# Attention on one Trainium2 core: the multiplication of the exponentials by the reciprocal of their sum, on GpSimd instead of the vector engine

## The chip, the core and the metric

The kernel runs as one launch on one core of a Trainium2 chip. The core has a matrix engine (TensorE; PE in the profile, its weight loads PEld), a vector engine (VectorE, DVE), a scalar engine (ScalarE, ACT), GpSimd (POOL) and a queue engine (SyncE, SP). They run side by side, each in its own program order, and wait for one another by semaphores. The metric is device time in microseconds (us); lower is better.

## The reference

The program is one attention layer followed by one mixture-of-experts layer. The change lies in the attention, for 4 sequences of 1024 rows, 512 columns and 16 heads of 128:

```python
q = rope(rmsnorm(x @ wq)); latent = x @ w_kv_down
k = rmsnorm(concat(rope(latent @ w_k_rope), latent @ w_k_nope)); v = latent @ wv
scores = einsum('bhqd,bhkd->bhqk', q, k) / sqrt(128)
scores = where(causal, scores, lowest)
attn = softmax(scores, axis=-1)          # exp(s - max) times 1 / sum of the exponentials
out = einsum('bhqk,bhkd->bhqd', attn, v).reshape(b, s, 16 * 128) @ wo
```

## The kernel before

The launch prepares split weights, runs the attention from about 0.1 to 2.8 ms of the span, and spends the rest on the experts. Every matrix product is done as three products of parts (`mm3`, lines 43 to 45: high by high, high by low, low by high), so most results are evicted twice: ScalarE writes a high part and the vector engine the low part.

The attention is 4 batches of 8 rounds, 32 rounds in all; a round does one pair of heads. A round has 8 *heads steps* (`kind == "head"`: project 128 rows of q and k, take their squares and rotary products, transpose them) and 16 *softmax steps* `u`. Step `u` works on tile `u`: 128 rows of one head. Its width, in columns of the score matrix, is (t + 1) * 128 because of the causal mask: 128, 256, 128, 256, 384, 512, 384, 512, 640, 768, 640, 768, 896, 1024, 896, 1024 for tiles 0 to 15. The last heads steps of a round fall into softmax steps 0 to 2, and the first seven of the next round into softmax steps 16 to 22. No scheduler orders the work: every engine runs the same list of steps (`plan`, `rounds`) and the code's order within a step is its order on that engine. What one tile goes through:

- TensorE, step u - 1 (`scores`): the scores of tile u into PSUM.
- The vector engine, step u (`maxima`): row maxima `at_row_max` (L578) and `at_shift` (L581).
- ScalarE, step u (`exponentials`): `at_probs` = exp (L462), three buffers, with the row sum.
- The vector engine, step u + 1 (`normalise`), behind the maxima of tile u + 1: the reciprocal `at_row_inv` (L590), two columns used in turn, and the product `at_probs` times `at_row_inv` (L592), in place.
- TensorE, step u + 2 (`turn_probs`, first in its step): transposes `at_turn` (L753), one per 128 columns, two buffers.
- ScalarE and the vector engine, step u + 2: the high part `at_pT_hi` (L410), ahead of that step's exponentials on ScalarE, and the low part `at_pT_lo` (L491), behind that step's reciprocal on the vector engine.
- TensorE, every second step (`value_products`): `at_pv`, then its eviction to `at_oT_hi` (ScalarE, L410, behind the exponentials) and `at_oT_lo` (vector engine, L491, last in the step), and two steps in four an output product (`outputs`), added by the vector engine (L615).

GpSimd's only work in a round is, for each heads step, `at_sums_eps` (L397) and `at_rstd` (L402, a power), for which it waits on ScalarE's squares. The helper `wait_apart` (L53, L54) puts a wait on a one-column addition of its own, ahead of the instruction that needs it.

Of the kernel before, what the change touches and what calls it, by code (L numbers as in the profile page):

```python
# [6 lines left out]
ALU = mybir.AluOpType  # L7
ACT = mybir.ActivationFunctionType
AXIS_X = mybir.AxisListType.X
F32 = mybir.dt.float32  # L10
# [5 lines left out]
P = 128  # L16
# [33 lines left out]
def wait_apart(eng, scratch, column, sem, value):  # L50


    eng.wait_ge(sem, value)  # L53
    eng.tensor_tensor(scratch[:, column:column + 1], scratch[:, 0:1], scratch[:, 0:1], ALU.add)  # L54
# [89 lines left out]
def attention(nc, x, w_kv_down, q_norm_rows, k_norm_col, cos, sin, w_hi_dram, w_lo_dram, x2_dram):  # L144
# [4 lines left out]
    STEPS = 2 * TB  # L149
# [5 lines left out]
    def step_of(u):  # L155
        group = u // GQ
        return group // 2, group % 2, GQ * (group // 2) + u % GQ
# [43 lines left out]
    with ExitStack() as ctx:  # L201
        def sb(name, shape, dt):
            return ctx.enter_context(nc.sbuf_tensor(name, shape, dt))
# [4 lines left out]
        def sem(name):  # L208
            return ctx.enter_context(nc.semaphore(name))
# [3 lines left out]
        mask_b = sb("at_mask_b", [P, P], BF16)  # L213
        minus_half = sb("at_minus_half", [P, TB], F32)
        scratch = sb("at_scratch", [P, 2], F32)
        ln_eps = sb("at_ln_eps", [P, TB], F32)
        att_eps = sb("at_att_eps", [P, 4], F32)
        cos_t = sb("at_cos", [P, TB, RQ], F32)
# [39 lines left out]
        row_inv = sb("at_row_inv", [P, 2], F32)  # L258
        probs = sb("at_probs", [P, 3, S], F32)
# [10 lines left out]
        consts_loaded, consts_made = sem("at_consts_loaded"), sem("at_consts_made")  # L270
# [14 lines left out]
        max_ready, shift_ready, exp_done, inv_ready, probs_ready = (  # L285
            sem("at_max"), sem("at_shift_ready"), sem("at_exp"), sem("at_inv"), sem("at_probs_ready"))
# [15 lines left out]
        def rounds(eng, b, step):  # L302


            def one_pass(p, first_head, with_next):
                for kind, n, ahead in plan(first_head, with_next):
                    step(kind, n, b * PAIRS + p + ahead, round_ring(b, p + ahead), round_turns(b, p + ahead))

            for i in range(AHEAD):
                step("head", i, b * PAIRS, round_ring(b, 0), round_turns(b, 0))  # L310
            with eng.Fori(0, PAIRS - 1) as p:
                one_pass(p, AHEAD, True)
            one_pass(PAIRS - 1, AHEAD, False)
# [56 lines left out]
        @block.gpsimd  # L370
        def _(pool):
            nc.gpsimd.memset(ident[:], 0.0).then_inc(consts_made, 1)
            nc.gpsimd.memset(ident_b[:], 0.0).then_inc(consts_made, 1)
            nc.gpsimd.memset(mask_b[:], 0.0).then_inc(consts_made, 1)
            nc.gpsimd.memset(minus_half[:], -0.5).then_inc(consts_made, 1)
            nc.gpsimd.memset(ln_eps[:], LN_EPS).then_inc(consts_made, 1)
            nc.gpsimd.memset(att_eps[:], ATT_EPS * DK).then_inc(consts_made, 1)
            pool.wait_ge(consts_made, 6)
            for m in (ident, ident_b):
                nc.gpsimd.affine_select(out=m[:], in_=m[:], compare_op=ALU.not_equal, fill=1.0, base=0,  # L380
                                        pattern=[[-1, P]], channel_multiplier=1).then_inc(consts_made, 1)
            nc.gpsimd.affine_select(out=mask_b[:], in_=mask_b[:], compare_op=ALU.is_ge, fill=MASKED, base=0,
                                    pattern=[[-1, P]], channel_multiplier=1).then_inc(consts_made, 1)
            pool.wait_ge(consts_loaded, 16 * 5)
            with pool.Fori(0, B) as b:
                pool.wait_ge(ln_aggr, b * TB + TB)
                nc.gpsimd.tensor_tensor(ln_var[:], mean_var[:, :, 1:2].rearrange("p t o -> p (t o)"),
                                        ln_eps[:], ALU.add).then_inc(ln_var_added, 1)
                pool.wait_ge(ln_var_added, b + 1)
                nc.gpsimd.tensor_tensor(ln_rstd[:], ln_var[:], minus_half[:], ALU.pow) \  # L390
                  .then_inc(ln_rstd_ready, 1)

                def step(kind, i, r, ring0, turns0):

                    if kind == "head" and i < TB:
                        pool.wait_ge(summed, r * TB + i + 1)
                        nc.gpsimd.tensor_tensor(sums_eps[:, i, :], sums[:, i, :], att_eps[:], ALU.add) \  # L397
                            .then_inc(eps_added, 1)
                        if i == 0:
                            pool.wait_ge(exp_done, r * STEPS)  # L400
                        pool.wait_ge(eps_added, r * TB + i + 1)
                        nc.gpsimd.tensor_tensor(rstd[:, i, :], sums_eps[:, i, :], minus_half[:, 0:4],  # L402
                                                ALU.pow).then_inc(rstd_ready, 1)

                rounds(pool, b, step)

# [82 lines left out]
        def _(dve):  # L489
# [9 lines left out]
            with dve.Fori(0, B) as b:  # L499
# [7 lines left out]
                for t in range(TB + 1):  # L507
# [5 lines left out]
                    if t >= 1:  # L513
                        n = t - 1
# [14 lines left out]
                def step(kind, u, r, ring0, turns0):  # L529
                    if kind == "head":  # L530
                        if 1 <= u <= TB:
                            n = u - 1
# [28 lines left out]
                        if u >= 3:  # L561
                            n = u - 3
# [21 lines left out]
                    def normalise():  # L584
                        if 1 <= u <= STEPS:
                            n = u - 1
                            width = (step_of(n)[2] + 1) * P
                            one = slice(n % 2, n % 2 + 1)
                            dve.wait_ge(exp_done, r * STEPS + n + 1)
                            nc.vector.reciprocal(row_inv[:, one], row_sum[:, one]).then_inc(inv_ready, 1)  # L590
                            dve.wait_ge(inv_ready, r * STEPS + n + 1)
                            nc.vector.tensor_scalar(probs[:, n % 3, 0:width], probs[:, n % 3, 0:width],  # L592
                                                    row_inv[:, one], None, ALU.mult).then_inc(probs_ready, 1)

                    def value_lows():
                        if u - SPLIT_LAG in pv_steps:
# [28 lines left out]

        @block.tensor
        def _(pe):
            pe.wait_ge(consts_made, 9)
            pe.wait_ge(down_lo_done, 1)
            with pe.Fori(0, B) as b:  # L630
                for t in range(TB):
# [1064 lines left out]
def build_program(nc, x, attn_w, w_kv_down, q_norm_rows, k_norm_col, cos, sin, norm_rows, router_w, shared_w,  # L1696
                  w12, out):
    def dram(name, shape):
        return nc.dram_tensor("scratch_" + name, tuple(shape), F32, kind="Internal").ap()

    w_hi_dram, w_lo_dram = dram("w_hi", [PAIRS, P, WQK + WO]), dram("w_lo", [PAIRS, P, WQK + WO])
    x2_dram = dram("x2", [T, D])
    prepare_weights(nc, attn_w, w_hi_dram, w_lo_dram)
    attention(nc, x, w_kv_down, q_norm_rows, k_norm_col, cos, sin, w_hi_dram, w_lo_dram,
              x2_dram.rearrange("(b s) d -> b s d", b=B))
    feed_forward(nc, x2_dram, norm_rows, router_w, shared_w, w12,
                 out.rearrange("b s d -> (b s) d"), dram)
# [43 lines left out]
```

## Time and profile before

| what | us |
|---|---|
| median of 3 runs (lowest, highest) | 4468.04 (4465.06, 4478.99) |
| span of the profiled execution | 4502.7 |
| busy in the span: PE, DVE, ACT, POOL | 3549.1, 2780.3, 1818.2, 1104.9 |

The profiled execution has no device time of its own in the results: its span of 4502.7 us is the trace from the first to the last instruction, and the work around the span is not in it. The profile names lines of the kernel before. An engine's idle time is put down to what ended it, the *releaser*; PE's busy time includes pipelined matmuls whose ends are modelled.

### The profile page before, as it was taken

To read this page: it belongs to the slowest core of one execution; us is meant where nothing else is said; L and a number is where in the kernel's file an instruction comes from. 1 tells how busy PE (TensorE), PEld (TensorE's weight loads), DVE (VectorE), ACT (ScalarE), POOL (GpSimd) and SP (SyncE) were. 2 spreads that over 40 slices of the span, in tenths; PEclk is the share of its full clock that TensorE was granted. 3 is DMA by queue.
4 is the path that set the end of the run, shared out by engine and by line. 5 is a ranking of instruction groups with operands and counts; after the bars stand their busy time and mean duration, and the time that the engine had idled before them with its cause. 6 is when DMAs were issued, how large, how long until landed. Compare 5 with 4: busy or idle time off the path is not lost. (4 is left out here: it accounts for less than half of the span.)

```text
span 4502.7 us, 75787 instructions
## 1 busy us (share of the span) xinstructions
PE 3549.1 (79%) x21026; PEld 3007.4 (67%) x21027; DVE 2780.3 (62%) x6881; ACT 1818.2 (40%) x5403; POOL 1104.9 (25%) x1670
## 2 busy tenths in 40 slices
PE   2888888889988788888889888578838888889900
PEld 1778877777877677877678877466626666667700
DVE  3678787678777778777778786455443333333444
ACT  2455554445554455554455454223213333333200
POOL 1110100110100110100110100233334544545276
PEclk7899999889999899989899999789969999999955
DMA  8010101010000110101110100443424344443277
GB/s 303 14 42 21 41 22 47 35 42 21 30 33 34 48 42 21 37 26 43 38 42 21 38 25 29 92 56 56 52 95 144 140 144 142 160 150 126 92 228 226
DMA packets 111032, 337.29 MB, mean 75 GB/s; under 512 B 16817, under 2 KB 17201, under 8 KB 105681
## 3 DMA queue, kind: packets, MB, share of 16 engines
q1 hardware_dynamic: 51472, 191.12, 14.3%
q0 software_dynamic: 31808, 94.60, 6.7%
q10 hardware_dynamic: 27648, 50.34, 2.9%
q8 instruction: 47, 0.77, 0.1%
q14 instruction: 57, 0.46, 0.0%
HBM read 241.04 MB, written 94.96 MB: 75 GB/s over the span
## 5 line engine op out<-in xcount | busy, mean ns | idle before, releaser
L397 POOL TENSOR_TENSOR at_sums_eps<-at_sums,at_att_eps 128x4 f32<-128x4 f32 x256 | 54.1, 212 | 2066.8 <-ACT at_squares L439 2066.8
L462 ACT ACTIVATE at_probs<-at_slot,at_shift,at_rstd 128x128 f32<-128x128 f32 (+7 forms) x512 | 426.6, 833 | 279.7 <-DVE at_shift L581 273.8
L410 ACT ACTIVATE at_pT_hi<-at_turn 128x512 fp32r<-128x512 f32 (+3 forms) x768 | 350.8, 494 | 420.3 <-PE at_turn L753 418.5
L753 PE MATMUL at_turn<-at_ident,at_probs 128*128 128x128 f32 x2304 | 373.2, 290 | 159.4 <-DVE at_probs L592 153.6
L439 ACT ACTIVATE at_squares<-at_slot 128x128 f32<-128x128 f32 x1024 | 269.8, 278 | 485.3 <-PE at_slot L45 485.3
L491 DVE TENSOR_TENSOR at_pT_lo<-at_turn,at_pT_hi 128x512 fp32r<-128x512 f32 (+3 forms) x768 | 401.5, 550 | 54.6 <-ACT at_pT_hi L410 49.3
L578 DVE TENSOR_REDUCE at_row_max<-at_slot 128x1 f32<-128x128 f32 (+7 forms) x512 | 382.8, 748 | 11.0 <-PE at_slot L685 10.5
L753 PEld LDWEIGHTS at_turn<-at_ident,at_probs 128*128 128x128 f32 x2304 | 259.7, 146 | 188.9 <-issue 164.6
L43 PE MATMUL at_pv<-at_pT_hi,at_lat_hi 128*128 128x256 f32 (+1 forms) x1280 | 369.7, 289 | 3.4 <-DVE at_oT_lo L491 3.1
L44 PE MATMUL at_pv<-at_pT_lo,at_lat_hi 128*128 128x256 f32 (+1 forms) x1280 | 363.5, 284 | 0.0
L45 PE MATMUL at_pv<-at_pT_hi,at_lat_lo 128*128 128x256 f32 (+1 forms) x1280 | 362.0, 283 | 0.0
L43 PE MATMUL at_slot<-at_wqk_hi,at_xT_hi 128*128 128x256 f32 x1024 | 303.3, 296 | 60.2 <-ACT at_probs L462 53.9
L43 PE MATMUL at_slot<-at_qkT_hi 128*128 128x512 f32 (+3 forms) x768 | 317.4, 413 | 0.0
L1442 POOL TENSOR_TENSOR ex_w_lo<-ex_w_raw,ex_w_hi x31 | 210.8, 6802 | 334.5 <-ACT ex_w_hi L1495 334.5
L45 PE MATMUL at_slot<-at_wqk_hi,at_xT_lo 128*128 128x256 f32 x1024 | 291.8, 285 | 0.0
L44 PE MATMUL at_slot<-at_wqk_lo,at_xT_hi 128*128 128x256 f32 x1024 | 291.4, 285 | 0.0
L43 PE MATMUL ex_gate_up<-ex_w_hi,ex_rowsT_hi 128*128 x640 | 271.4, 424 | 20.4 <-issue 10.8
L44 PE MATMUL at_slot<-at_qkT_lo,at_qkT_hi 128*128 128x512 f32 (+3 forms) x768 | 284.0, 370 | 0.0
L1528 DVE TENSOR_TENSOR ex_inner<-ex_gate_up,ex_silu 128x256 f32<-128x256 f32 x160 | 67.9, 425 | 349.9 <-ACT ex_silu L1479 349.4
L45 PE MATMUL at_slot<-at_qkT_hi,at_qkT_lo 128*128 128x512 f32 (+3 forms) x768 | 281.9, 367 | 0.0
L592 DVE TENSOR_SCALAR at_probs<-at_probs,at_row_inv 128x128 f32<-128x128 f32 (+7 forms) x512 | 266.3, 520 | 18.2
L558 DVE TENSOR_TENSOR at_qk<-at_slot,at_q_norm 128x256 f32<-128x256 f32 x256 | 107.7, 421 | 257.8 <-ACT at_squares L439 257.4
(270 smaller groups left out, 10178.5 us busy)
## 6 DMA issues: line engine op xcount, KB each, us to landing
ex_w_raw<-in_w SPq DMA_DIRECT2D x32, 1536.0 KB, 7.4
scratch_y<-ex_y ACTq DMA_DIRECT2D x160, 256.0 KB
at_wqk_hi<-scratch_w_hi SPq DMA_DIRECT2D x32, 640.0 KB, 3.9
at_wqk_lo<-scratch_w_lo SPq DMA_DIRECT2D x32, 640.0 KB, 5.1
at_wvo_hi<-scratch_w_hi SPq DMA_DIRECT2D x32, 512.0 KB, 3.6
at_wvo_lo<-scratch_w_lo SPq DMA_DIRECT2D x32, 512.0 KB, 4.4
pw_raw<-in_attn_w SPq DMA_DIRECT2D x8, 1280.0 KB, 8.2
at_x_in<-in_x SPq DMA_DIRECT2D x4, 2048.0 KB, 10.7
```

What stands on the lines that cost most here:

```text
L43: pe.matmul(out, a, b, start=start, stop=False)
L44: pe.matmul(out, a, b_rest, start=False, stop=False)
L45: last = pe.matmul(out, a_rest, b, start=False, stop=stop)
L410: nc.scalar.activation(dst, src, ACT.Copy, **more).then_inc(signal, 1)
L439: last = nc.scalar.activation(squares[:, k, :], banks("qk", u)[:, k * DK:(k + 1) * DK], ACT.Square, accum_out=sums[:, u, k:k + 1])
L462: nc.scalar.activation(probs[:, u % 3, 0:width], banks("scores", u)[:, 0:width], ACT.Exp, bias=shift[:, u % 2:u % 2 + 1], scale=rstd[:, t, ...
L491: nc.vector.tensor_tensor(dst, src, high, ALU.subtract).then_inc(signal, 1)
L558: nc.vector.tensor_tensor(qk[:, u % 4, 0:2, :], tile[:, 0:2, :], q_norm[:].unsqueeze(1).to_broadcast([P, 2, DK]), ALU.mult) \
L578: nc.vector.tensor_reduce(row_max[:, one], banks("scores", u)[:, 0:width], AXIS_X, ALU.max).then_inc(max_ready, 1)
L592: nc.vector.tensor_scalar(probs[:, n % 3, 0:width], probs[:, n % 3, 0:width], row_inv[:, one], None, ALU.mult).then_inc(probs_ready, 1)
L753: last = nc.tensor.transpose(turn[:, w % 2, k - blocks[0], :], probs[:, (u - 2) % 3, k * P:(k + 1) * P], ident[:])
L1442: nc.gpsimd.tensor_tensor(w_lo[:, slot, :], w_raw[:, slot, :], w_hi[:, slot, :], ALU.subtract).then_inc(w_lo_done, 1)
```

## The change

The product moves from the vector engine's `normalise` to a new branch in GpSimd's step. GpSimd first runs a one-column addition that carries the wait for the reciprocal (`wait_apart`, unchanged, below), then the product, with the same operands, buffers and width. It signals the same semaphore `probs_ready`, for which TensorE waits as before. The vector engine keeps the reciprocal and, from tile 2 of a round on, waits before it for the product of two tiles earlier, because the two columns of `at_row_inv` are used in turn. The two other edits give the new scratch column its start value.

```diff
+        pool_scratch = sb("at_pool_scratch", [P, STEPS + 1], F32)
...
+            nc.gpsimd.memset(pool_scratch[:], 0.0).then_inc(consts_made, 1)
+            pool.wait_ge(consts_made, 7)
...
                         nc.gpsimd.tensor_tensor(rstd[:, i, :], sums_eps[:, i, :], minus_half[:, 0:4],
                                                 ALU.pow).then_inc(rstd_ready, 1)
+                    if kind == "softmax" and 1 <= i <= STEPS:
+                        n = i - 1
+                        width = (step_of(n)[2] + 1) * P
+                        wait_apart(pool, pool_scratch, i, inv_ready, r * STEPS + n + 1)
+                        nc.gpsimd.tensor_scalar(probs[:, n % 3, 0:width], probs[:, n % 3, 0:width],
+                                                row_inv[:, n % 2:n % 2 + 1], None, ALU.mult) \
+                            .then_inc(probs_ready, 1)
...
                     def normalise():
                         if 1 <= u <= STEPS:
                             n = u - 1
-                            width = (step_of(n)[2] + 1) * P
                             one = slice(n % 2, n % 2 + 1)
                             dve.wait_ge(exp_done, r * STEPS + n + 1)
+                            if n >= 2:
+                                dve.wait_ge(probs_ready, r * STEPS + n - 1)
                             nc.vector.reciprocal(row_inv[:, one], row_sum[:, one]).then_inc(inv_ready, 1)
-                            dve.wait_ge(inv_ready, r * STEPS + n + 1)
-                            nc.vector.tensor_scalar(probs[:, n % 3, 0:width], probs[:, n % 3, 0:width],
-                                                    row_inv[:, one], None, ALU.mult).then_inc(probs_ready, 1)
```

```python
def wait_apart(eng, scratch, column, sem, value):
    eng.wait_ge(sem, value)
    eng.tensor_tensor(scratch[:, column:column + 1], scratch[:, 0:1], scratch[:, 0:1], ALU.add)
```

On the vector engine, this is softmax step 6 before, from the maxima of tile 6 over the normalising of tile 5 to the low parts of tile 4 (`at_exp`, `at_inv` and the like in brackets are the semaphores that an instruction waits for).

```order
L577 REGISTER_ALU
L578 TENSOR_REDUCE at_row_max<-at_slot 128x1 [waits at_slot_filled]
L580 REGISTER_ALU
L581 TENSOR_SCALAR at_shift<-at_row_max,at_rstd 128x1 [waits at_max]
L590 RECIPROCAL at_row_inv<-at_row_sum 128x1 [waits at_exp]
L592 TENSOR_SCALAR at_probs<-at_probs,at_row_inv 128x512 [waits at_inv]
L608 REGISTER_ALU
L491 TENSOR_TENSOR at_pT_lo<-at_turn,at_pT_hi 128x3x128 [waits at_turn_hi]
```

The same place in the changed kernel, whose lines are numbered 9 or 10 higher:

```order
L586 REGISTER_ALU
L587 TENSOR_REDUCE at_row_max<-at_slot 128x1 [waits at_slot_filled]
L589 REGISTER_ALU
L590 TENSOR_SCALAR at_shift<-at_row_max,at_rstd 128x1 [waits at_max]
L600 RECIPROCAL at_row_inv<-at_row_sum 128x1 [waits at_probs_ready,at_exp]
L615 REGISTER_ALU
L500 TENSOR_TENSOR at_pT_lo<-at_turn,at_pT_hi 128x3x128 [waits at_turn_hi]
```

The product is gone from this queue, so the low parts follow the reciprocal directly, and the reciprocal has one wait more. The order on TensorE and ScalarE is the same in both kernels.

On GpSimd, the end of a round's softmax steps before holds only the first two heads steps of the next round:

```order
L397 TENSOR_TENSOR at_sums_eps<-at_sums,at_att_eps 128x4 [waits at_summed]
L400 REGISTER_ALU
L402 TENSOR_TENSOR at_rstd<-at_sums_eps,at_minus_half 128x4 [waits at_eps_added,at_exp]
L396 REGISTER_ALU
L397 TENSOR_TENSOR at_sums_eps<-at_sums,at_att_eps 128x4 [waits at_summed]
L402 TENSOR_TENSOR at_rstd<-at_sums_eps,at_minus_half 128x4 [waits at_eps_added]
```

In the changed kernel the products of tiles 14 and 15 stand there too:

```order
L54 TENSOR_TENSOR at_pool_scratch<-at_pool_scratch 128x1 [waits at_inv]
L410 TENSOR_SCALAR at_probs<-at_probs,at_row_inv 128x896
L398 ISA
L399 TENSOR_TENSOR at_sums_eps<-at_sums,at_att_eps 128x4 [waits at_summed]
L402 REGISTER_ALU
L404 TENSOR_TENSOR at_rstd<-at_sums_eps,at_minus_half 128x4 [waits at_eps_added,at_exp]
L53 REGISTER_ALU
L54 TENSOR_TENSOR at_pool_scratch<-at_pool_scratch 128x1 [waits at_inv]
L410 TENSOR_SCALAR at_probs<-at_probs,at_row_inv 128x1024
L398 REGISTER_ALU
L399 TENSOR_TENSOR at_sums_eps<-at_sums,at_att_eps 128x4 [waits at_summed]
L404 TENSOR_TENSOR at_rstd<-at_sums_eps,at_minus_half 128x4 [waits at_eps_added]
```

The product of tile 15 stands behind the first heads step's power; tiles 0 to 14 have only one another ahead of them.

## Rows read from the trace of the kernel before

**Rows 1.** Waits of PE, 100 to 2800 us: total, times, longest.
```profile
PE at_turn L753 <- DVE at_probs L592: 153.6, 128, 2.9
...
PE at_slot L43 <- ACT at_probs L462: 53.9, 28, 1.9
```
**Rows 2.** Busy time by stretch: window, length; busy per engine (instructions); PE clock.
```profile
935.00:950.00 15.00, 14.40 (x98) 12.71 (x97) 14.37 (x35) 8.39 (x19) 0.00 (x0) 1.00 0.00 0
```
**Rows 3.** Timeline of PE, one round: start, duration, instruction, [idle before].
```profile
925.72 0.47 PE L753 MATMUL at_turn<-at_ident,at_probs 128*128 128x128 f32 x1 [2.91 <-DVE at_probs L592]
...
928.41 0.69 PE L753 MATMUL at_turn<-at_ident,at_probs 128*128 128x128 f32 x2 [1.44 <-DVE at_probs L592]
...
936.82 0.66 PE L753 MATMUL at_turn<-at_ident,at_probs 128*128 128x128 f32 x4 [0.40 <-DVE at_probs L592]
...
938.73 0.54 PE L753 MATMUL at_turn<-at_ident,at_probs 128*128 128x128 f32 x3 [0.20 <-DVE at_probs L592]
...
941.67 0.62 PE L753 MATMUL at_turn<-at_ident,at_probs 128*128 128x128 f32 x4
...
955.25 0.84 PE L753 MATMUL at_turn<-at_ident,at_probs 128*128 128x128 f32 x6
...
967.36 0.39 PE L43 MATMUL at_slot<-at_wqk_hi,at_xT_hi 128*128 128x256 f32 x1 [1.92 <-ACT at_probs L462]
```
**Rows 4.** The costliest groups of the whole page: the product on the vector engine.
```profile
L592 DVE TENSOR_SCALAR at_probs<-at_probs,at_row_inv 128x128 f32<-128x128 f32 (+7 forms) x512 | 266.3, 520 | 18.2
```
**Rows 5.** Timeline of DVE, the same round.
```profile
927.74 0.15 DVE L590 RECIPROCAL at_row_inv<-at_row_sum 128x1 f32<-128x1 f32 x1
927.93 0.35 DVE L592 TENSOR_SCALAR at_probs<-at_probs,at_row_inv 128x256 f32<-128x256 f32 x1
...
935.03 0.42 DVE L491 TENSOR_TENSOR at_oT_lo<-at_pv,at_oT_hi 128x256 fp32r<-128x256 f32 x1 [0.61 <-ACT at_oT_hi L410]
...
936.09 0.15 DVE L590 RECIPROCAL at_row_inv<-at_row_sum 128x1 f32<-128x1 f32 x1
...
937.99 0.15 DVE L590 RECIPROCAL at_row_inv<-at_row_sum 128x1 f32<-128x1 f32 x1
...
940.60 0.15 DVE L590 RECIPROCAL at_row_inv<-at_row_sum 128x1 f32<-128x1 f32 x1
...
953.41 0.15 DVE L590 RECIPROCAL at_row_inv<-at_row_sum 128x1 f32<-128x1 f32 x1
```
**Rows 6.** Timeline of ACT, the same round.
```profile
933.58 0.38 ACT L410 ACTIVATE at_pT_hi<-at_turn 128x256 fp32r<-128x256 f32 x1 [1.75 <-PE at_turn L753]
...
937.51 0.60 ACT L410 ACTIVATE at_pT_hi<-at_turn 128x512 fp32r<-128x512 f32 x1 [0.54 <-PE at_turn L753]
```
**Rows 7.** Groups of POOL's instructions, whole span: busy, mean ns, idle before.
```profile
L1442 POOL TENSOR_TENSOR ex_w_lo<-ex_w_raw,ex_w_hi x31 | 210.8, 6802 | 334.5 <-ACT ex_w_hi L1495 334.5
...
L54 POOL TENSOR_TENSOR ex_scratch<-ex_scratch 128x1 f32<-128x1 f32 x320 | 64.0, 200 | 93.8 <-PE ex_turn L1555 63.4 <-DVE ex_token L1509 10.3 <-issue 0.5
...
L1329 POOL CAST di_tile_n<-di_tile_i 128x160 f32<-128x160 int32 x1 | 0.3, 318 | 0.1
...
L921 POOL CAST ft_token<-ft_token_i 128x32 f32<-128x32 int32 x1 | 0.2, 211 | 0.1
```
**Rows 8.** Timelines: a hand-over from DVE to POOL, and two one-column additions.
```profile
788.35 0.63 DVE L505 BATCH_NORM_AGGREGATE at_mean_var<-at_stats 128x2 f32<-128x6 f32 x8
789.06 0.20 POOL L387 TENSOR_TENSOR at_ln_var<-at_mean_var,at_ln_eps 128x8 f32<-128x8 f32 x1 [74.09 <-DVE at_mean_var L505]
...
3045.96 0.34 POOL L54 TENSOR_TENSOR ft_pool_scratch<-ft_pool_scratch 128x1 f32<-128x1 f32 x2
```
**Rows 9.** Timelines, end of the same round: GpSimd's first power, DVE's next wait.
```profile
971.76 1.01 POOL L402 TENSOR_TENSOR at_rstd<-at_sums_eps,at_minus_half 128x4 f32<-128x4 f32 x1
...
977.68 0.42 DVE L558 TENSOR_TENSOR at_qk<-at_slot,at_q_norm 128x256 f32<-128x256 f32 x1 [2.63 <-ACT at_squares L439]
```
**Rows 10.** Busy time and clock by stretch, behind PE's idle time at 965.4 us.
```profile
969.00:972.00 3.00, 3.00 (x16) 3.00 (x16) 0.59 (x3) 1.80 (x10) 0.43 (x2) 0.51 0.00 0
```

More of the change, by code:

```diff
@@ L377, in _ @@
             nc.gpsimd.memset(att_eps[:], ATT_EPS * DK).then_inc(consts_made, 1)
-            pool.wait_ge(consts_made, 6)
+            nc.gpsimd.memset(pool_scratch[:], 0.0).then_inc(consts_made, 1)
+            pool.wait_ge(consts_made, 7)
             for m in (ident, ident_b):
@@ L627, in _ @@
         def _(pe):
-            pe.wait_ge(consts_made, 9)
+            pe.wait_ge(consts_made, 10)
             pe.wait_ge(down_lo_done, 1)
```

## The prediction, on record before the changed kernel ran

> **What bounds the kernel now.** The change touches only the attention's softmax steps, so I read first who waits for the product, then the engines' busy time where it runs, and then the timelines of one round, which repeats 32 times.
>
> In the list of TensorE's waits, the largest in the attention is for exactly this product: 153.6 us in 128 waits, that is four in each of 32 rounds and 4.8 us a round; one for the last exponentials takes 53.9 us in 28 rounds [rows 1]. So the product's *latency* is on TensorE's path at four places. Between 935 and 950 us both TensorE (14.40 of 15 us) and the vector engine (14.37) are nearly full at full clock [rows 2]. Which of the two sets the pace decides the sign, and the timeline of TensorE answers it. Its waits for the product are those for tiles 0, 1, 5 and 6, of 2.91, 1.44, 0.40 and 0.20 us; from tile 7 (no wait) to the end of the softmax steps it waits for none, until the 1.92 us for the last exponentials [rows 3]. So TensorE paces the stretch, and the vector engine, though full, keeps just ahead. Work taken off the vector engine can at most give back what TensorE waits; a longer way from reciprocal to product is paid wherever TensorE stands waiting.
>
> **What the change removes.** 512 products on the vector engine, 266.3 us at a mean of 520 ns [rows 4], or 8.3 us a round. Does that bring any of the four waits forward? Tile 0's and tile 1's reciprocals come at the end of chains of heads steps and exponentials in which no product stands. Tile 5's reciprocal follows `at_oT_lo`, for which the vector engine had already sat idle 0.61 us waiting for ScalarE [rows 5]; ScalarE in turn had waited for tile 3's transposes on TensorE [rows 6]. Only tile 6's reciprocal lies behind a product (tile 5's) in an unbroken queue, and its wait is 0.20 us. The relief is therefore worth 0.2 us a round at most, and the other 8 us become idle time.
>
> **What it adds.** From reciprocal to TensorE's transposes, before, took 0.67 us for tile 1 (927.74 to 928.41) and 0.73 for tile 5 (936.09 to 936.82) [rows 3, 5]. The new way has five parts:
> - the reciprocal, 0.15 us [rows 5];
> - its signal to GpSimd, 0.08: the vector engine's last statistic ended at 788.98 and GpSimd started at 789.06 [rows 8];
> - the one-column addition, 0.14: two of them took 0.34 together, at 0.20 each [rows 7, 8];
> - the product, M;
> - the signal to TensorE, taken as the vector engine's: its product ended at 928.28 and the transposes began at 928.41, so 0.13 [rows 3, 5].
>
> Together 0.50 us + M. The trace has no GpSimd multiplication by a per-row scalar, so M is bounded from both sides. Below: GpSimd's conversions read one tensor and write one; 160 columns take 318 ns and 32 take 211, that is 0.84 ns a column, with 0.18 us fixed [rows 7]. Above: its two-tensor subtraction of the expert weights, 3072 columns (4 x 512 of w1 and 2 x 512 of w2) in 6802 ns against 200 ns for one column, 2.15 ns a column [rows 7]. The product streams one tensor and holds one number per row, so it is nearest to the conversions: I take M = 0.40 us at 256 columns, 0.50 at 384, 0.61 at 512, 0.83 at 768 and 1.04 at 1024. No price gives a gain at these places, since 0.50 us without M is already most of the old way.
>
> The Trainium skill speaks against this change: its GPSIMD Engine Reference (introduction, and § 4.1 Engine selection) calls GpSimd the wrong engine for ordinary elementwise arithmetic, about 2 times slower than the vector engine on two inputs and roughly at line rate on one. As an estimate, twice the vector engine's time (0.70 us at 256 columns, about 1.0 at 512) would put the sum below at 4523 us; no row of this trace shows the product itself.
>
> **The sum, one round.** I carry TensorE's delay through the tiles.
> - Tile 0: the product is about 0.2 us later, but TensorE waits again 1.44 us at tile 1, which takes it up: nothing.
> - Tile 1: 0.90 instead of 0.67 us: TensorE is 0.23 late.
> - Tiles 2 to 4: TensorE runs without these waits, so 0.23 stays.
> - Tile 5: its reciprocal comes 0.23 late (through TensorE, ScalarE, vector engine, as above), and the way is 1.11 instead of 0.73: 0.61 late.
> - Tile 6: the vector engine's queue is a product of some 0.5 us shorter, so the product is ready in time, and the old wait of 0.20 disappears: 0.41 late.
> - Tile 7: its reciprocal follows ScalarE's `at_pT_hi` of tile 5, which waits for tile 5's transposes [rows 6], so 940.60 + 0.61 + 1.11 = 942.32; TensorE would be there at 941.67 + 0.41 = 942.08 [rows 3, 5]. A new wait of 0.24: 0.65 late.
> - Tile 11, the tightest that I found later: 953.41 + 0.65 + 0.50 + 0.83 = 955.39, TensorE 955.25 + 0.65 = 955.90 [rows 3, 5]. No wait, 0.51 us to spare.
> - Tile 15: on GpSimd it stands behind the next round's first power, which ends at 972.77 [rows 9]; with 0.14 + 1.04 it ends near 974, while TensorE is in the next projections, which hide it. Its cover gone, it would cost its own 1.2 us. The vector engine has 2.63 us of idle time at that place [rows 9].
>
> Nothing later gives the delay back: the wait for the last exponentials hangs on ScalarE behind TensorE's own transposes, so it moves along. The vector engine's new wait, for the product of two tiles earlier, is over a whole step before it is asked for. So 0.65 us a round, times 32 rounds, 21 us. The profiled execution's span is 4502.7 us and the median of the runs 4468.04; the delay is set on the median: **4489 us**, 0.5% more. With the signal to TensorE at the 0.06 us that tile 5 shows, tiles 1, 5 and 7 lose 0.07 less each, 14 us in all; this forecast's own range is 4477 to 4500. A measurement of this kernel can tell about 0.3%, 13.4 us, from no change.
>
> **Rivals.**
> - *GpSimd streams at the two-tensor rate*, 2.15 ns a column. M is 0.75, 1.30 and 1.85 us at 256, 512 and 768 columns. Tile 1: 0.58; tile 5: 0.58 + 1.07 = 1.65; tile 6: 1.45; tile 7: 944.05 against 943.12, so 2.38; tile 11: 958.14 against 957.63, so 2.89. Times 32: 92 us, 4560. For it: the only wide GpSimd instruction in the trace runs so. Against: that one reads two tensors. Halfway between the rates (0.58, 0.97 and 1.35 us) the same steps give 1.56 a round, 50 us, 4518.
> - *The clock.* After the 1.92 us idle at 965.4, a 3 us stretch ran at 0.51 [rows 3, 10], the 1.2 GHz level. If the new gaps (at tile 5, 0.40 + 0.38) bring that about once a round, 1.5 us are lost each time: 48 us more, 4537. Against: gaps of 0.40 and 0.20 lie between 935 and 939 and the clock there is 1.00 from 935 on [rows 2, 3]. It decides from a gap near 1.9 us.
> - *GpSimd and the vector engine get in each other's way.* If the vector engine stood still while a product runs, it would lose 0.67 us (576 columns) where it lost 0.52; being full, it would then set the pace and lose some 0.15 on ten tiles, 1.5 us a round: 4537 too. The Trainium skill (SBUF — State Buffer, § SBUF: two separate sides) has such a lock, for vector instructions with two SBUF inputs against a GpSimd instruction that reads SBUF. In these steps the vector engine's large inputs come from PSUM, one of each pair; by that rule only the rotary products beside tile 15 collide, where the 2.63 us of idle time covers it.
> - *Faster: the vector engine sets the pace.* If TensorE's full rows hid waiting (its ends are modelled), tiles 5 to 14 would each gain about half a us, 5 us a round and 150 in all: 4320. For it: 14.37 of 15 us. Against: TensorE's waits in that stretch add up to 0.60 us. It would decide only if TensorE's rows between 939 and 965 held more hidden idle time than the 0.65 us of delay.
> - *No change.* The delay is taken up by slack that the rows don't show, or the signals are quicker: within 0.3%.
>
> **Chances.** One-tensor rate with the sum above, 0.57 (0.40 of it above 13.4 us, 0.17 below); halfway 0.12; two-tensor rate 0.14; clock or interference 0.06; taken up, 0.05; faster 0.06. So slower 0.72, same 0.22, faster 0.06. The range goes from 4467, no loss at all, to 4562, the two-tensor bound; outside lie the faster case and mixtures above.
>
> **What would show it.** The changed profile should have GpSimd products of 0.40 us at 256 columns and 1.04 at 1024; TensorE's waits in a round, now ended by GpSimd, at tiles 0, 1 (about 1.7 us), 5 (0.8) and 7 (0.2), none at 6; the vector engine some 8 us a round less busy with no other wait shortened; a round 0.65 us longer. A GpSimd row with more than 1.5 us at 512 columns, TensorE at half clock between 937 and 965, or a wait at tile 11 would make the forecast too low; a shorter TensorE stretch from tile 7 to tile 15 would make it wrong in sign.

## The result, and the profile after

The changed kernel takes **4673.45 us** (median of 4 runs, 4672.04 to 4675.37) against 4469.34 for the kernel before (4465.06 to 4478.99): 204 us more, a ratio of **1.0451**, 95% interval 1.0437 to 1.0466. The forecast was 4489 us, its range ended at 4562: the sign was right, the size was not.

Of the profiled executions' 167.4 us (4670.1 against 4502.7), the attention has more than all: from its first statistics to its last accumulation it grew by 193.4 us, and the rest, which the change does not touch, came out 26 us shorter: the profiled execution of before has 1806 us there, all the others of this document 1764 to 1789. So I read the attention. First the busy time by stretch (columns as in [rows 2]), of before:

```profile
108.90:2805.20 2696.30, 2325.22 (x15616) 2064.33 (x15616) 2054.02 (x5531) 1358.91 (x4660) 319.99 (x520) 0.93 0.09 33
```

and of after:

```profile
109.90:2999.60 2889.70, 2392.20 (x15616) 2111.14 (x15616) 1836.76 (x5019) 1353.54 (x4660) 1286.77 (x1544) 0.90 0.09 31
```

The same 15616 matmuls. TensorE's idle time (length less busy) goes from 371.1 to 497.5, that is **+126.4 us**; its busy time from 2325.2 to 2392.2, **+67.0**, at a mean clock of 0.90 instead of 0.93. Together they are the 193.4, and they have to be read apart.

**The idle time.** TensorE's waits after, 100 to 2960 us (to set beside [rows 1]):

```profile
PE at_turn L760 <- POOL at_probs L410: 277.4, 217, 3.5
...
PE at_slot L43 <- ACT at_probs L471: 53.9, 28, 1.9
```

The attention now ends at 2999.6 us, and up to there the waits for the product are 279.3 us; before they were 153.6. The growth of 125.7 is nearly the whole of the new idle time. From the costliest groups after (to set beside [rows 4]) the reason can be read, and what became of the vector engine's relief; the third row is the low parts before:

```profile
L410 POOL TENSOR_SCALAR at_probs<-at_probs,at_row_inv 128x128 f32<-128x128 f32 (+7 forms) x512 | 884.7, 1728 | 0.0
...
L500 DVE TENSOR_TENSOR at_pT_lo<-at_turn,at_pT_hi 128x512 fp32r<-128x512 f32 (+3 forms) x768 | 401.1, 550 | 348.7 <-ACT at_pT_hi L419 346.4
...
L491 DVE TENSOR_TENSOR at_pT_lo<-at_turn,at_pT_hi 128x512 fp32r<-128x512 f32 (+3 forms) x768 | 401.5, 550 | 54.6 <-ACT at_pT_hi L410 49.3
```

The product takes 1728 ns in the mean, 3.3 times the 520 of the vector engine. The vector engine, 217 us less busy, stands idle 348.7 us ahead of its low parts, where it stood 54.6 before: it got no further, it waits longer. GpSimd's timeline in one round, with the products of tiles 0, 5, 7 and 9:

```profile
977.93 0.19 POOL L54 TENSOR_TENSOR at_pool_scratch<-at_pool_scratch 128x1 f32<-128x1 f32 x1 [5.42 <-DVE at_row_inv L600]
978.10 0.61 POOL L410 TENSOR_SCALAR at_probs<-at_probs,at_row_inv 128x128 f32<-128x128 f32 x1
...
989.61 1.56 POOL L410 TENSOR_SCALAR at_probs<-at_probs,at_row_inv 128x512 f32<-128x512 f32 x1
...
995.31 1.57 POOL L410 TENSOR_SCALAR at_probs<-at_probs,at_row_inv 128x512 f32<-128x512 f32 x1
...
1001.46 2.21 POOL L410 TENSOR_SCALAR at_probs<-at_probs,at_row_inv 128x768 f32<-128x768 f32 x1
```

and TensorE's in the same round (to set beside [rows 3]):

```profile
978.84 0.47 PE L760 MATMUL at_turn<-at_ident,at_probs 128*128 128x128 f32 x1 [3.45 <-POOL at_probs L410]
...
981.78 0.68 PE L760 MATMUL at_turn<-at_ident,at_probs 128*128 128x128 f32 x2 [1.69 <-POOL at_probs L410]
...
987.85 0.54 PE L760 MATMUL at_turn<-at_ident,at_probs 128*128 128x128 f32 x3 [0.59 <-POOL at_probs L410]
...
991.23 0.66 PE L760 MATMUL at_turn<-at_ident,at_probs 128*128 128x128 f32 x4 [1.37 <-POOL at_probs L410]
...
996.93 0.66 PE L760 MATMUL at_turn<-at_ident,at_probs 128*128 128x128 f32 x4 [0.81 <-POOL at_probs L410]
...
1011.45 0.87 PE L760 MATMUL at_turn<-at_ident,at_probs 128*128 128x128 f32 x6 [0.44 <-POOL at_probs L410]
...
1023.61 0.45 PE L43 MATMUL at_slot<-at_wqk_hi,at_xT_hi 128*128 128x256 f32 x1 [1.93 <-ACT at_probs L471]
1024.28 0.41 PE L43 MATMUL at_slot<-at_wqk_hi,at_xT_hi 128*128 128x256 f32 x1
...
1024.92 0.41 PE L43 MATMUL at_slot<-at_wqk_hi,at_xT_hi 128*128 128x256 f32 x1
```

Waits for the product stand at tiles 0, 1, 4, 5, 7 and 11 of nearly every round, and at tile 15 of 26 rounds (0.37 us in the mean of these). Tile 10 has a new wait of 0.19, which the vector engine's low parts end. By the timelines of all 32 rounds TensorE waited 4.92 us a round at these transposes before and 8.95 after.

**The busy time.** The last two rows, behind the wait for the last exponentials, take 0.41 us each and start 0.64 apart, three matmuls further on. In a round before, the same ones take 0.28 and start 0.35 apart, behind the same wait:

```profile
1047.74 0.39 PE L43 MATMUL at_slot<-at_wqk_hi,at_xT_hi 128*128 128x256 f32 x1 [1.92 <-ACT at_probs L462]
...
1048.21 0.28 PE L43 MATMUL at_slot<-at_wqk_hi,at_xT_hi 128*128 128x256 f32 x1
...
1048.56 0.28 PE L43 MATMUL at_slot<-at_wqk_hi,at_xT_hi 128*128 128x256 f32 x1
```

The clock of these stretches, of before:

```profile
1047.00:1050.00 3.00, 2.25 (x19) 2.26 (x20) 0.76 (x2) 0.99 (x4) 0.00 (x0) 1.00 0.00 0
```

and of after:

```profile
1023.00:1026.00 3.00, 2.40 (x12) 2.40 (x13) 0.62 (x2) 0.83 (x3) 0.01 (x1) 0.63 0.00 0
```

I took the clock of the attention in stretches of 1 us and counted 2 x (1 - clock) of each as time at the 1.2 GHz level: 402 us before, 552 after. It comes in two places of a round: around the first two tiles, 8.5 us a round before and 10.6 after; and behind the wait for the last exponentials, 0.5 us a round before and 2.9 after. Before, that second stretch came in 5 of the 28 rounds that another round of the batch follows (they lasted 81.1 or 81.2 us, the others 78.5 to 79.0; the round of [rows 10] is one of the five). After, it comes in 27 of 28, and these last 85.3 or 85.4.

What this costs: of the 150 us more at 1.2 GHz, 106 fall on time in which TensorE works (249 us before, 355 after), the others on its waits. Three matmuls take 0.64 us there instead of 0.35, so nearly half of the 106 is lost, some 50 us of the 67. The Trainium skill (TensorE: Matmul & The Clock Gate, HAM oscillation — how this bites in real kernels) reckons the penalty in the same way, as half the time at the lower clock; the 0.64 against 0.35 here nearly agrees. Most of the other 17 is waiting that the modelled ends of the matmuls hide: tile 11's transposes start 0.11 us after the matmul ahead of them before, and 0.71 after (1010.74 to 1011.45), so 0.60 later, of which the row shows 0.44 as idle. So the new waits cost more than the 126 us that the profile calls idle, some 140.

### The profile page after: what moved, and what is told of

Same layout as the page of the kernel before. It is cut to its first block and busy times, and to the rows that moved or that the text cites. A ratio compares the mean times of both kernels' runs of the same rounds, so it can differ in the third digit from the quotient of the medians.

```text
span 4670.1 us, 77260 instructions
## 1 busy us (share of the span) xinstructions
PE 3614.7 (77%) x21026; PEld 3053.2 (65%) x21027; DVE 2562.5 (55%) x6369; ACT 1812.8 (39%) x5403; POOL 2070.5 (44%) x2695
## 5 line engine op out<-in xcount | busy, mean ns | idle before, releaser
L410 POOL TENSOR_SCALAR at_probs<-at_probs,at_row_inv 128x128 f32<-128x128 f32 (+7 forms) x512 | 884.7, 1728 | 0.0
L760 PE MATMUL at_turn<-at_ident,at_probs 128*128 128x128 f32 x2304 | 376.2, 292 | 287.3 <-POOL at_probs L410 279.3
L500 DVE TENSOR_TENSOR at_pT_lo<-at_turn,at_pT_hi 128x512 fp32r<-128x512 f32 (+3 forms) x768 | 401.1, 550 | 348.7 <-ACT at_pT_hi L419 346.4
L54 POOL TENSOR_TENSOR at_pool_scratch<-at_pool_scratch 128x1 f32<-128x1 f32 x512 | 99.8, 195 | 758.0 <-DVE at_row_inv L600 758.0
L43 PE MATMUL at_slot<-at_wqk_hi,at_xT_hi 128*128 128x256 f32 x1024 | 317.1, 310 | 60.2 <-ACT at_probs L471 53.9
L45 PE MATMUL at_slot<-at_wqk_hi,at_xT_lo 128*128 128x256 f32 x1024 | 306.3, 299 | 0.0
L44 PE MATMUL at_slot<-at_wqk_lo,at_xT_hi 128*128 128x256 f32 x1024 | 305.5, 298 | 0.0
```

The source lines that it names most:

```text
L43: pe.matmul(out, a, b, start=start, stop=False)
L44: pe.matmul(out, a, b_rest, start=False, stop=False)
L45: last = pe.matmul(out, a_rest, b, start=False, stop=stop)
L410: nc.gpsimd.tensor_scalar(probs[:, n % 3, 0:width], probs[:, n % 3, 0:width], row_inv[:, n % 2:n % 2 + 1], None, ALU.mult) \
L500: nc.vector.tensor_tensor(dst, src, high, ALU.subtract).then_inc(signal, 1)
L760: last = nc.tensor.transpose(turn[:, w % 2, k - blocks[0], :], probs[:, (u - 2) % 3, k * P:(k + 1) * P], ident[:])
```

## The experiments

The theory to test: TensorE's waits for a slow GpSimd product make the loss, and part of it comes as lower clock. The rivals: GpSimd disturbs the vector engine; the per-row operand makes the product slow; the clock is a loss of its own, from another cause. Here are the changed kernel and the twelve others in one table, each compared with the kernel before on the same chip; idle and busy are TensorE's in the attention against 371.1 and 2325.2, and the last column is the time at 1.2 GHz against 402, all in us, from one profile each and against the one profile of before (busy time holds the filling matmuls of the last four).

| kernel | median (before) | ratio, 95% | idle | busy | at 1.2 GHz |
|---|---|---|---|---|---|
| changed | 4673.45 (4469.34) | 1.0451, 1.0437–1.0466 | +126 | +67 | +150 |
| GpSimd tiles 0–7 | 4620.37 (4476.64) | 1.0314, 1.027–1.0358 | +88 | +49 | +135 |
| GpSimd tiles 8–15 | 4567.2 (4476.64) | 1.0215, 1.0173–1.0257 | +49 | +42 | +56 |
| product beside | 4492.8 (4476.64) | 1.0041, 1.0022–1.0061 | +1 | +9 | +20 |
| beside, and waited for | 4685.75 (4476.64) | 1.0475, 1.0435–1.0516 | +179 | +28 | +73 |
| copy | 4525.16 (4471.76) | 1.0111, 1.0094–1.0128 | +13 | +39 | +92 |
| product by a constant | 4627.58 (4471.76) | 1.0348, 1.033–1.0365 | +101 | +63 | +138 |
| two-tensor product | 4562.49 (4471.76) | 1.0199, 1.0182–1.0216 | +37 | +48 | +124 |
| tiles 0, 1 earlier | 4468.93 (4471.76) | 0.9988, 0.997–1.0005 | -35 | +25 | +53 |
| before, filled at the end | 4476.16 (4479.15) | 0.9993, 0.998–1.0007 | -38 | +34 | -12 |
| changed, filled at the end | 4632.12 (4479.15) | 1.0344, 1.0318–1.0369 | +83 | +70 | +60 |
| before, filled at both | 4440.49 (4479.15) | 0.9912, 0.9892–0.9932 | -141 | +97 | -293 |
| changed, filled at both | 4610.56 (4479.15) | 1.0301, 1.0276–1.0327 | -15 | +142 | -230 |

**Which tiles.** GpSimd multiplies tiles 0 to 7 only, or 8 to 15 only; the vector engine keeps the others.

```diff
-                    if kind == "softmax" and 1 <= i <= STEPS:
+                    if kind == "softmax" and 1 <= i <= STEPS and (i - 1 < 8):
...
+                            if not ((n < 8)):
...
+                                nc.vector.tensor_scalar(probs[:, n % 3, 0:width], probs[:, n % 3, 0:width],
+                                                        row_inv[:, one], None, ALU.mult).then_inc(probs_ready, 1)
```

> GpSimd does the products of tiles 0 to 7 of a round, the vector engine those of tiles 8 to 15. The changed kernel's rows price GpSimd's product at 0.29 us + 2.5 ns a column. Theory A (only what TensorE waits for a late product is paid): with that price the working of the prediction gives 3.1 us a round by tile 7, of 4.0 us in all, so about three quarters or more of the measured loss of 204 us: 4600 to 4660 us. Rival B (the loss goes with GpSimd's busy time, by interference with the other engines): tiles 0 to 7 hold 2560 of 9216 columns, 28 per cent of the loss: about 4526 us.

> The other half: the vector engine does the products of tiles 0 to 7, GpSimd those of tiles 8 to 15. Theory A: TensorE has slack at most of these tiles; only tile 11 is late, 953.41 + 0.50 + 2.21 = 956.12 against 955.25, 0.87 us a round, and about 0.4 at tile 15: 4497 to 4520 us. Rival B: 72 per cent of the columns and so of the loss: about 4616 us.

The first half costs 144 us, the second 91; together that is 30 more than both at once, so the two do not simply add. The first lies where the theory had it. The second is a miss: the theory had said 4497 to 4520 for it. Its waits:

```profile
PE at_turn L767 <- DVE at_probs L606: 156.0, 128, 2.9
...
PE at_turn L767 <- POOL at_probs L410: 42.0, 82, 1.5
```

The vector engine's own four waits a round stay at 156 us, and GpSimd adds 42: 0.47 us at tile 8 and 0.44 at tile 11 of every round, 0.51 at tile 15 of 14 rounds, and 1.46 at tile 14 of the four rounds that end a batch. The new idle time, 49 us, is near the 41 that the theory had counted (0.87 + 0.4 a round); it had no term for the 42 us of longer busy time, and that is what it missed. The prediction's carrying had seen only tile 11 of these as tight. At 2.5 ns a column a wide tile is late without any delay carried to it (tile 11: 953.41 + 0.50 + 2.21 = 956.12 against 955.25 [rows 3, 5]). The clock's second stretch came in 14 of 28 rounds here.

**Does GpSimd disturb, or is it waited for?** The vector engine keeps every product. GpSimd does one of the same kind and width at the same point on a tensor idle then (`xn`), which nobody needs; in the second kernel TensorE waits for that one too.

```diff
+                        pool.wait_ge(own_done, r * STEPS + n)
+                        wait_apart(pool, pool_scratch, i, inv_ready, r * STEPS + n + 1)
+                        own = xn[:].rearrange("p t d -> p (t d)")[:, 0:width]
+                        nc.gpsimd.tensor_scalar(own, own,
+                                                own_one[:, 0:1], None, ALU.mult) \
+                            .then_inc(own_done, 1)
```

The second kernel adds, on TensorE:

```diff
+                            pe.wait_ge(own_done, r * STEPS + u - 1)
```

> The vector engine keeps all products. GpSimd does, at the same point and width, a product by 1.0 on a tensor that is idle there, for which TensorE doesn't wait (the next layer normalisation waits until the last one is done). Theory A: nobody waits for it, so no change: 4455 to 4485 us. Rival B: the same 28 us of GpSimd work a round slow the vector engine, so most of the loss is there: 4550 to 4673 us or more.

> As e3_beside, but TensorE's transposes also wait for GpSimd's product on the idle tensor. So the way from reciprocal to transposes is as long as in the changed kernel, but the vector engine keeps its own products too. Theory A: the wait is what costs and the vector engine's relief is worth little (at most the 0.2 us a round of tile 6, and what the fuller queue adds): 4660 to 4720 us. Rival B: as e3_beside. A third reading, that the relief was worth much and hid part of a larger loss: above 4750 us.

The work beside costs 16 us, a little more than the 4485 that the theory allowed; the wait costs 193 more, as it had said. The disturbance is small: the vector engine's products take 525 ns in the mean beside it, 520 without. And the waiting alone makes a loss as large as the whole, with the vector engine as loaded as ever. The relief is then worth some 12 us (4685.75 against 4673.45), and the two intervals overlap, so it is not told from nothing. Behind these 12 us stand two opposite differences that I did not separate: without the relief TensorE waited 10.6 us a round instead of 8.95, yet was busy 39 us less, at 1.2 GHz for 475 us instead of 552. The clock's second stretch came in 5 of 28 rounds, as in the kernel before, and not in 27. So the totals agree in part by chance: most rounds of both kernels last 85.3 us.

**Which part of the product is slow.** Three kernels put another instruction in the product's place, with all waits kept. The copy leaves the normalisation out, the constant scales wrongly, the two-tensor form computes the same as the product.

```diff
-                        nc.gpsimd.tensor_scalar(probs[:, n % 3, 0:width], probs[:, n % 3, 0:width],
-                                                row_inv[:, n % 2:n % 2 + 1], None, ALU.mult) \
+                        nc.gpsimd.tensor_copy(probs[:, n % 3, 0:width], probs[:, n % 3, 0:width]) \
```

```diff
-                                                row_inv[:, n % 2:n % 2 + 1], None, ALU.mult) \
+                                                0.01, None, ALU.mult) \
```

```diff
+                        nc.gpsimd.tensor_tensor(probs[:, n % 3, 0:width], probs[:, n % 3, 0:width],
+                                                row_inv[:, n % 2:n % 2 + 1].to_broadcast([P, width]), ALU.mult) \
```

> The changed kernel with a copy in place on GpSimd instead of the product (the probabilities stay unnormalised). Theory A with the price of the conversions (0.18 us + 0.84 ns a column): the prediction's own sum, 21 us, so about 4490 us; this tests the working of the delay at the price that was assumed. If the copy costs what the product does, or if the loss isn't one of duration: about 4670 us.

> The changed kernel with the product by a constant 0.01 instead of the row's own reciprocal (the probabilities are scaled wrongly). If reading one number per row makes GpSimd's product slow: about 1 us at 1024 columns and about 4490 us. If it is the multiplication itself: 2.8 us at 1024 columns and about 4670 us.

> The changed kernel with the product as an instruction of two tensors, the second being the reciprocal repeated over the columns. If it runs at the rate of the two-tensor subtraction of the experts (0.20 us + 2.15 ns a column; 2.4 us at 1024), Theory A gives 2.9 us a round by the prediction's working, 4561 us, or about 4600 if the measured loss runs above that working by the factor that it does in the changed kernel (6.4 to 4.0). If only the instruction's place counted and not its duration: about 4670 us.

GpSimd's groups by form (busy, mean ns of one), of the copy:

```profile
L410 POOL COPY at_probs<-at_probs 128x1024 f32<-128x1024 f32 x64 | 66.4, 1038 | 0.0
...
L410 POOL COPY at_probs<-at_probs 128x512 f32<-128x512 f32 x64 | 39.0, 610 | 0.0
```

of the product by a constant:

```profile
L410 POOL TENSOR_SCALAR at_probs<-at_probs 128x1024 f32<-128x1024 f32 x64 | 177.5, 2774 | 0.0
...
L410 POOL TENSOR_SCALAR at_probs<-at_probs 128x512 f32<-128x512 f32 x64 | 95.2, 1488 | 0.0
```

and of the two-tensor product:

```profile
L410 POOL TENSOR_TENSOR at_probs<-at_probs,at_row_inv 128x1024 f32<-128x1024 f32 x64 | 121.2, 1893 | 0.0
...
L410 POOL TENSOR_TENSOR at_probs<-at_probs,at_row_inv 128x512 f32<-128x512 f32 x64 | 66.6, 1040 | 0.0
```

The copy takes just what the prediction took for M (0.61 at 512 columns, 1.04 at 1024), but the kernel came out at 4525 us and not at the 4490 expected. The constant saves only 0.08 us, so it is the tensor-by-scalar multiplication itself that is slow, not the operand fetched per row; and the same product with the reciprocal broadcast as a second tensor takes two thirds of the time. The time of that kernel, 4562, is the 4561 that was expected of it, but by luck: the expectation had 2.15 ns a column and no lower clock, the run 1.67 ns and 48 us of longer busy time. The prediction's carrying, done again with each measured M, can be set beside four measured idle times:

| GpSimd's instruction | us at 512 columns | worked out, x32 | measured idle | time |
|---|---|---|---|---|
| copy | 0.61 | 21 | +13 | +53 |
| two-tensor product | 1.04 | 59 | +37 | +91 |
| product by a constant | 1.49 | 117 | +101 | +156 |
| product (the change) | 1.57 | 127 | +126 | +204 |

The carrying has the order right. For the change it comes within 1 us of the idle time; for the other three it lies 8 to 22 us above it. The time is 40 to 78 us above the idle in each row. Most of this is the longer busy time, 39 to 67 us, and the copy shows that it comes with even 13 us of new idle time. One thing stays open: the constant's product is 0.08 us shorter than the changed kernel's, which by the carrying is 10 us, and it was 48 us faster. Of the 45 us between the two profiled executions 30 lie in the attention, and 16 in the part that the change does not touch.

**The waits at the first tiles.** In the kernel before, the vector engine does the products of tiles 0 and 1 earlier, among the heads steps.

```diff
                     if kind == "head":
+                        if u in (TB + 1, TB + 2):
+                            normalise_tile(u - TB - 1, r)
...
-                        if 1 <= u <= STEPS:
+                        if 3 <= u <= STEPS:
+                            normalise_tile(u - 1, r)
```

> The kernel before, with the products of tiles 0 and 1 still on the vector engine, but ahead of the heads step that stands before softmax steps 1 and 2, instead of behind that step's maxima. TensorE waits 2.91 and 1.44 us for these products, and the vector engine is idle 1.26 and 0.97 us at that place. Theory A (the way to TensorE is what is paid): tile 1's product comes about 1.4 us earlier, and up to 1.4 us a round are gained: 4425 to 4455 us. Rival: the wait only passes to the exponentials and scores behind it, no change: 4460 to 4480 us.

No difference, as the rival had said, and not the 4425 to 4455 of the theory. The wait for the product shrank, but another stood behind it:

```profile
PE at_turn L757 <- DVE at_qkT_lo L579: 96.4, 64, 1.9
...
PE at_turn L757 <- DVE at_probs L535: 20.1, 68, 0.4
```

35 us of idle time gone, 25 us of busy time come, at 1.2 GHz for 53 us more: the clock took back most of it.

**The clock by itself.** Matmuls that nobody reads fill a wait: eleven in the wait for the last exponentials ("at the end"), in the kernel before and in the changed one; then also 34 in the waits between the last heads steps and tile 1 ("at both").

```diff
+                def filler(count, added):
+                    pe.wait_ge(out_added, added)
+                    for _ in range(count):
+                        nc.tensor.matmul(out_ps[:, 0:GQ * P], lat_hi[:, 0, :], xT_hi[:, 0, 0:GQ * P])
...
+                    if u == STEPS - 1:
+                        filler(11, r * TB + 4)
```

At both places the kernels have this too:

```diff
+                            if u > TB:
+                                filler(6, r * TB)
...
+                            if u in (2, 3):
+                                filler({2: 14, 3: 8}[u], r * TB)
```

> The kernel before, with 11 matmuls of no use (256 columns, into the output product's free PSUM bank, about 1.3 us) on TensorE behind the transposes of tile 13, where it waits 1.92 us for the last exponentials. Theory C (a part of the loss is TensorE's clock: a 1.2 GHz stretch behind this wait, which comes in about one of five rounds of the kernel before and lengthens it from 78.6 to 81.2 us, and in every round of the changed kernel): some 2.6 us less in 5 or 6 rounds, 4452 to 4465 us. Theory A alone (only waits count): no change, 4465 to 4480 us.

> The same 11 matmuls in the changed kernel. Theory C: the 1.2 GHz stretch of 2.5 us behind that wait disappears from nearly all rounds: about 70 us gained, 4590 to 4620 us. Theory A alone: the matmuls fill a wait and change nothing: 4665 to 4685 us.

> As f1_before_end, and also 6, 6, 14 and 8 such matmuls in the four waits at the start of the softmax steps (1.11, 1.04, 2.91 and 1.44 us). Theory C: TensorE's clock stays up there too, and the 5.9 us that it works at 1.2 GHz from tile 1's transposes on shrink by up to 2.9 us a round: 4380 to 4440 us. Rival: ScalarE and the vector engine set the pace in those steps, so only what f1_before_end shows. If the matmuls delay the real work: above 4480 us.

> The same in the changed kernel. Theory C: the 70 us of f2_after_end and up to 90 more: 4510 to 4580 us; what then remains over f3_before_both is the waiting alone, 126 us by the trace. Theory A alone: 4665 to 4685 us.

At the end, the filling gives the kernel before nothing and the changed one 41 us, against 70 expected: it takes away the second of the two low stretches in all rounds (552 us at 1.2 GHz become 462, and half of these 90 is 45). The other one stays. Filled at both places, the kernel before becomes **0.9% faster** than it was, the fastest version of all, though it does 1440 matmuls more. All four times lie above what the clock theory had forecast (the third by half a us), so less came back than it had said; what the filling itself costs was not separated. The attention of the kernel before, filled at both:

```profile
111.30:2764.30 2653.00, 2422.58 (x17056) 2175.08 (x17056) 2046.63 (x5532) 1364.78 (x4660) 320.20 (x520) 0.98 0.09 33
```

and the changed kernel's, filled the same:

```profile
111.60:2934.80 2823.20, 2467.07 (x17056) 2193.29 (x17056) 1833.35 (x5020) 1352.59 (x4660) 1286.68 (x1544) 0.97 0.09 31
```

The clock is back at 0.98 and 0.97, and the difference between the two is still 170 us: 125.7 of idle time and 44.5 of busy time, for 62 us more at 1.2 GHz. Filled at the end, the pair differs by 156 us, with 121.6 and 35.2, for 72 us. So the new waits show as some 125 us of idle time with or without the low stretches, and filling takes 48 us (end) and 34 us (both) off the 204. The longer busy time that stays is the clock's only in part: 55 us (both) and 29 us (end) of the time at 1.2 GHz fall on TensorE's work, nearly half of which is some 25 and 14 us; the rest is again about as much as the waiting that modelled ends hide. The 39 us that the kernel before gained are a loss of this kind that it always had.

## Why the prediction was wrong, point by point

- **TensorE paces, and the product is on its path:** right. The wait alone, with nothing taken off the vector engine, makes a loss as large (1.0475).
- **The relief is worth little:** right in time (some 12 us, not told from nothing); it became idle time. The bound of 0.2 us a round does not hold for waits: with the longer way the relief saves 1.6 us a round of them, which longer busy time at the lower clock takes back.
- **The way, 0.50 us + M:** the 0.50 nearly holds. At tile 0 the reciprocal starts at 977.70, the addition at 977.93 (0.23, as taken), the product at 978.10 (0.17 against 0.14), and from its end at 978.71 to the transposes at 978.84 are the 0.13 taken: 0.53 in all.
- **M, the step that failed:** taken as 0.18 us and 0.84 ns a column from conversions, bounded above by 2.15 ns. It is 0.29 us and 2.5 ns a column: 0.93 us at 256 columns, 1.57 at 512, 2.21 at 768, 2.85 at 1024, above the upper bound. With it the same carrying gives 127 us instead of 21, which is 106 of the 184 us by which the forecast was low. The choice rested on counting the tensors read; the runs show that counting is no guide, since the one-tensor product is slower than the two-tensor one. Both bounds were rows of other operations, and the range should have treated them as such. The Trainium skill (GPSIMD Engine Reference, § 4.1 Engine selection) says about twice the vector engine's time for two inputs and roughly line rate for one. The two-tensor form, 1147 ns in the mean against the 520 of the vector engine's product, agrees (2.2 times); the one-input product, 3.3 times, does not, and here the measurement decides.
- **The carrying through the tiles:** right as a working up to tile 7, and right in its sum, 127 us with the measured M against 126.4, partly by luck. A wait at tile 4 takes half a us of what I had put at tile 5. At tile 11 the carrying with the measured M has 0.87 and the profile shows a wait of 0.44; the 0.19 at tile 10, which the carrying does not have, and the wait at tile 15, said to be hidden, make up for that (0.37 in 26 of 32 rounds). Its product stands behind the power of the next round, as foreseen, but TensorE gets there first:

```profile
943.42 1.04 POOL L404 TENSOR_TENSOR at_rstd<-at_sums_eps,at_minus_half 128x4 f32<-128x4 f32 x1
...
944.60 2.85 POOL L410 TENSOR_SCALAR at_probs<-at_probs,at_row_inv 128x1024 f32<-128x1024 f32 x1
```

- **The clock, the second step that failed:** it was a rival of 48 us, left with a few per cent because it should decide only "from a gap near 1.9 us". TensorE is busy 67 us longer, some 50 of it by the lower clock, and this needs no new gap of that size: it comes behind the wait of 1.92 that was always there, in 27 of 28 rounds instead of 5, and around the longer waits at the first tiles. I had taken [rows 10] for what every round shows, and so for a cost already paid; it was one of the five long rounds. The copy shows it as a step of its own: with M exactly as forecast the time is 4525, not 4489, with 13 us of new idle time and 39 of longer busy time.
- **Interference:** small, 0.4% with the product beside. **Faster:** refuted by the time and by the vector engine's 348.7 us of idle time. Outside the range the prediction had left "mixtures above", the slow product together with the clock, without a chance of their own; it was such a mixture.
- Of the signs named for a forecast too low, two came: more than 1.5 us at 512 columns, and a wait at tile 11. Half clock between 937 and 965 did not: the stretch that answers to it ran at full clock.

What stays open: why the second low stretch falls in 5 of 28 rounds of the kernel before and in 27 of the changed one. The amount of waiting does not decide it: the kernel that waits for the product beside has more new idle time, 179 us, and the stretch in 5 rounds; the copy has 13 us, and the stretch in 17. The runs show where it falls and that filled waits remove it. Of the timed 204 us the attention's profile explains 193.

## What to carry to other kernels

Before work is moved to another engine, take the price from a row of the same operation in the same operand form there; where there is none, neighbours give an idea and no bound, and the upper end of the range must lie well above them. When a change adds waits to TensorE in many small pieces, allow for the clock too: here 126 us of idle time came with 67 us of longer busy time, the copy's 13 with 39, and the 179 of the product waited for beside with only 28, so the price does not follow the waits. Look at several rounds before a low clock in one is taken for the rule.

## What the runs showed of the hardware

- GpSimd, 128 rows of float32, from SBUF to SBUF: copy 0.18 us + 0.84 ns a column, two-tensor product with a broadcast operand 0.19 + 1.67, product by a per-row scalar 0.29 + 2.5, by a constant 0.08 us less. The tensor-by-scalar form takes 0.35 us at 256 columns on the vector engine and is the slowest of these here (0.93).
- 1440 idle matmuls, 45 in each of 32 rounds, raised the attention's mean clock from 0.93 to 0.98 and made the kernel before 0.9% faster.
